# One transformer layer with attention, attention again and a routed FFN: setup traffic spread out, a second unit's masks copied by ScalarE, new instruction orders

### What is the reference?

```python
mod = silu(c) @ wmod                          # shifts, scales and gates of each batch
h = layernorm(x) * (1 + ca) + sa
x = x + ga * causal_attention(h @ W + b)      # "a": one head of 128
h = layernorm(x) * (1 + cb) + sb
h = h + attn(rmsnorm(h, g1))                  # "f", "q": 16 query heads, 4 key heads of 64, rope, causal
y = rmsnorm(h, g2)                            # "t": the token routing
vals, idx = top_k(y @ router_w + router_b, 2)
# a token's place among its expert's tokens, counted over all batches, has to be under 512,
# otherwise it is dropped there and y itself is taken in place of the expert's output
m = max(kept experts of the token)
out = x + gb * (h + sum_k softmax(vals)[k] * (expert_m(y) if kept[k] else y))
# expert(y) = gelu((y @ w2) * (y @ w1)) @ w3
```

### What does the change do?

- The second unit's masks are copied into the banks by ScalarE too (before: the third unit's alone). The four TensorE mask matmuls of that unit go.
- All five orders are new.
- Zero writes: the first quarter of the table is issued ahead of the gates, the others in pieces of a twelfth of the rest behind the spreads of the reciprocals of batches 0 to 2; the first sendings each wait for their own quarter.
- The loads of x tiles 1 and 2 go behind the weights of the projections; the expert weights are loaded one expert at a time, behind the stores of batches 0 to 7.
- ScalarE parts the halves of the heads ahead of its first `a_qk` and copies the rope tables at its first `a_ta` (before: all at its first `f_xrT`).
- For the last batch, the row's base is formed as gate times h plus x, with the term of the score added by VectorE.
- ScalarE runs one Gelu on a scratch value ahead of the loop over blocks; the first block's row number is read ahead of the wait for the scatters.

```diff
-MASKED_BY_COPY = (2,)
+MASKED_BY_COPY = (1, 2)
...
 PE_ORDER = """
-    q_T10< q_V21<< q_V20<< q_S2< q_R0< a_xnT> q_T00< q_T01< t_rank<< a_pva f_q1< a_qk> f_q2< t_wo1< a_va> q_T03<
-    t_wo0< a_sa> q_T11< q_R1< q_S0 q_R2< q_T12< f_q3< f_v< t_xfT< q_V0< t_logits< q_T21< q_T22< f_xrT q_T20<
-    q_S1 a_ta> q_T23< q_V1< t_cum< f_k q_T02 f_q0 q_T13
+    q_T11<< q_T22<< q_V0<< t_xfT<< f_q3<< q_T20<< t_logits<< q_V1<< a_va t_cum<< q_T21<< q_T02< q_R2<< f_xrT<
+    q_S1< a_ta q_T00< q_T23<< a_xnT> a_pva t_rank<< q_V20<< q_V21<< f_k< f_q0< a_qk> q_T01< f_v< q_T03< a_sa>
+    q_S2< q_R0< f_q1< t_wo1< t_wo0< q_T10< q_T13< q_T12< f_q2< q_S0 q_R1<
 """
...
 ACT_ORDER = """
-    a_sq<< q_c10<< q_c13<< q_b0<< a_xnT q_c00<< q_c01<< q_e20<< q_e21<< a_qk q_e22<< q_e23<< a_xr<< t_sq<<
-    q_c03<< q_b1<< q_c11<< a_ea q_b2<< q_e02< q_c12<< q_e01< f_v<< t_xfT<< q_e00< q_e03< q_c21<< q_c20<< f_xrT<
-    t_gexp<< q_c22<< a_ta q_c23<< q_e11< q_e12< q_e13< q_e10< q_c02< q_k23< q_k21< q_k22< q_k20<
+    f_xrT< q_c21<< q_c02< a_ta q_c00< q_c23<< a_xnT> q_e10< q_e11< q_e12< q_e13< q_k22< q_k21< a_qk> q_k23<
+    q_k20< q_c01< q_c03< a_sq< f_v< a_ea> q_b0< q_e21< q_e23< q_e22< q_e20< q_c13< q_c10< a_xr< q_c12< t_sq<
+    q_b1< q_c11< q_e02 q_e03 q_c22< t_xfT< q_e01 q_e00 q_k12 q_c20< q_k11 q_k13 q_k10 t_gexp< q_b2<
 """
...
-            for n in range(1, XIN):
-                load_x(n)
             sp.dma_start(g1_col[:, :], g1.rearrange("(p a) -> p a", a=1)).then_inc(s_wf, 16)
...
             sp.dma_start(wqk_loaded[:, 0:HQ, :], wq.rearrange("c (h d) -> c h d", h=HQ)).then_inc(s_wf, 16)
+            for n in range(1, XIN):
+                load_x(n)
...
-            for e in range(E):
+            def load_expert(e):
...
+            sp.wait_ge(s_zeros, 1)
+            zero_part(0, 0, E)
             sp.wait_ge(s_xfzero, 1)
             for n in range(2):
                 load_gate(n)
-            sp.wait_ge(s_zeros, 1)
-            zero_part(0)
...
-                    if n == XIN:
-                        zero_part(1)
-                    elif n == XIN + 1:
-                        zero_part(2)
-                        zero_part(3)
...
+                    piece = 4 * n + SPREADS.index(part)
+                    if piece < 4 * (ZERO_PARTS - 1):
+                        zero_part(1 + piece // 4, E // 4 * (piece % 4), E // 4)
...
+                    if n < E:
+                        load_expert(n)
...
+            first = sp.value_load(blk_row[0:1, 0:1], min_val=0, max_val=DUMP - P)
             for k in range(2):
                 sp.wait_ge(s_scat[k], 16 * NBATCH // 2 * NT)
...
+                if item == "a_ta" and n == 0:
+                    pe.wait_ge(s_halves, 3)
+                    rope_tables()
                 if item == "f_xrT" and n == 0:
                     pe.wait_ge(s_wf, LOADED_F)
                     pe.wait_ge(s_halves, 6)
-                    rope_tables()
...
                 elif item == "a_qk":
+                    if n == 0:
+                        part_halves()
...
+            act.wait_ge(s_scored, NBATCH - 1)
+            nc.scalar.activation(squares3[:, 0, 0:1], squares3[:, 0, 0:1], ACT.Gelu)
             act.wait_ge(s_tab, 1)
...
+                elif item == "t_base" and n == NBATCH - 1:
+
+                    pool.wait_ge(s_gate[k], 16 * (n // 2 + 1))
+                    pool.wait_ge(s_xf, n + 1)
+                    gate = xf[k][:, :, R_GATE:R_GATE + D]
+                    base = xf[k][:, :, R_BASE:R_BASE + D]
+                    nc.gpsimd.tensor_tensor(base, h[:, :, :], gate, ALU.mult).then_inc(s_pbase, 1)
+                    nc.gpsimd.tensor_tensor(base_tmp[:, :, :], xf[k][:, :, 0:D], gate, ALU.mult).then_inc(s_pbase, 1)
+                    pool.wait_ge(s_pbase, 3 * n + 2)
+                    nc.gpsimd.tensor_tensor(base, base_all[:, 2 * n:2 * n + 2, :], base, ALU.add).then_inc(s_pbase, 1)
...
-                    if n == 0:
-                        pool.wait_ge(s_zeroed, 16 * ZERO_PARTS)
+                    if n < ZERO_PARTS:
+
+                        pool.wait_ge(s_zeroed[n], 16 if n == 0 else 16 * 4)
...
+                        for i in range(NT):
+                            last = stt(xf[k][:, i, R_BASE:R_BASE + D], base_tmp[:, i, :], drop_score[:, i:i + 1],
+                                       xf[k][:, i, R_BASE:R_BASE + D], ALU.mult, ALU.add)
+                        last.then_inc(s_base, 1)
```

More of the change, by code:

```diff
@@ L89 @@
 PE_ORDER = """
-    q_T10< q_V21<< q_V20<< q_S2< q_R0< a_xnT> q_T00< q_T01< t_rank<< a_pva f_q1< a_qk> f_q2< t_wo1< a_va> q_T03<
-    t_wo0< a_sa> q_T11< q_R1< q_S0 q_R2< q_T12< f_q3< f_v< t_xfT< q_V0< t_logits< q_T21< q_T22< f_xrT q_T20<
-    q_S1 a_ta> q_T23< q_V1< t_cum< f_k q_T02 f_q0 q_T13
+    q_T11<< q_T22<< q_V0<< t_xfT<< f_q3<< q_T20<< t_logits<< q_V1<< a_va t_cum<< q_T21<< q_T02< q_R2<< f_xrT<
+    q_S1< a_ta q_T00< q_T23<< a_xnT> a_pva t_rank<< q_V20<< q_V21<< f_k< f_q0< a_qk> q_T01< f_v< q_T03< a_sa>
+    q_S2< q_R0< f_q1< t_wo1< t_wo0< q_T10< q_T13< q_T12< f_q2< q_S0 q_R1<
 """
 DVE_ORDER = """
-    q_m13<< q_m10<< q_o1<<< t_cum<<< a_xn f_k<< f_q0<< t_keep<<< q_o21<<< q_o20<<< t_score<<< q_m20<< q_m23<<
-    t_rank<<< q_m21<< q_r1<< a_pva< q_m22<< f_q1<< a_x2< f_q2<< a_va a_st> t_wo<< a_sa t_row<<< q_r2<< q_m02<
-    t_xf<< q_m01< q_m00< f_q3<< q_m03< q_o0<< t_logits<< t_top<< a_ln2< q_m11< q_r0< q_m12<
+    q_m01<< q_m00<< q_o0<<< f_q3<<< t_logits<<< t_top<<< q_o1<<< a_va< t_cum<<< t_keep<<< t_score<<< q_m10<<
+    q_m11<< q_m12<< q_m13<< a_pva< t_rank<<< q_o20<<< q_o21<<< q_r0<< f_k<< f_q0<< a_x2< a_st> a_sa q_m21<<
+    q_m23<< f_q1<< q_m22<< q_m20<< t_row<<< q_r1<< t_wo<< a_ln2< f_q2<< a_xn> q_m02< t_xf<< q_m03< q_r2<<
 """
 ACT_ORDER = """
-    a_sq<< q_c10<< q_c13<< q_b0<< a_xnT q_c00<< q_c01<< q_e20<< q_e21<< a_qk q_e22<< q_e23<< a_xr<< t_sq<<
-    q_c03<< q_b1<< q_c11<< a_ea q_b2<< q_e02< q_c12<< q_e01< f_v<< t_xfT<< q_e00< q_e03< q_c21<< q_c20<< f_xrT<
-    t_gexp<< q_c22<< a_ta q_c23<< q_e11< q_e12< q_e13< q_e10< q_c02< q_k23< q_k21< q_k22< q_k20<
+    f_xrT< q_c21<< q_c02< a_ta q_c00< q_c23<< a_xnT> q_e10< q_e11< q_e12< q_e13< q_k22< q_k21< a_qk> q_k23<
+    q_k20< q_c01< q_c03< a_sq< f_v< a_ea> q_b0< q_e21< q_e23< q_e22< q_e20< q_c13< q_c10< a_xr< q_c12< t_sq<
+    q_b1< q_c11< q_e02 q_e03 q_c22< t_xfT< q_e01 q_e00 q_k12 q_c20< q_k11 q_k13 q_k10 t_gexp< q_b2<
 """
 POOL_ORDER = """
-    a_rstd2< f_q3<< a_rstd> f_k< f_q0< t_base<< f_q1< a_rms< t_rms< f_q2< s_send<
+    t_rms<<< f_q2<<< f_q3<<< t_base<<< f_k<< f_q0<< a_rstd2< f_q1<< a_rms<< s_send<< a_rstd>
 """
 SP_ORDER = """
-    q_w0<<< d_gate<<<< q_d2<<< q_w1<<< q_w20<<< q_w21<<< d_load>>> d_store<<<< q_d0<< q_d1<<
+    q_d2<<< d_gate<<<< q_w20<<< q_w21<<< d_load>>> q_d0<< q_w0<< d_store<<<< q_d1<< q_w1<<
 """
@@ L136, in ring_uses @@
             uses.append((item, n))
-    first = uses.index(("f_xrT", 0))
+    first = uses.index(("a_ta", 0))
     uses = uses[2:first] + uses[0:2] + uses[first:]
@@ L408, in adaln_layer @@
         s_ys = [sem(f"y_stored{k}") for k in range(YBUFS)]
-        s_zeroed = sem("tables_zeroed")
+        s_zeroed = [sem(f"rows_zeroed{k}") for k in range(ZERO_PARTS)]
         s_zeros = sem("zeros_ready")
@@ L520, in load_gate, with zero_part @@
                              .to_broadcast([P, NT, D])).then_inc(s_gate[n % 2], 16)
[L522 to L526, removed]
+            def zero_part(n, first, count):
+                sp.dma_start(xs_dram.rearrange("(e n p r) d -> p n e (r d)", e=E, n=ZERO_PARTS, p=P)
+                             [:, n, first:first + count, :],
+                             zeros[:, :].unsqueeze(1).to_broadcast([P, count, ROWS // ZERO_PARTS // P * ROW])
+                             ).then_inc(s_zeroed[n], 16)
+            sp.wait_ge(s_zeros, 1)
+            zero_part(0, 0, E)
             sp.wait_ge(s_xfzero, 1)
@@ L574, in _ @@
                 wait(sp, s_yb, j + 1 - XBUFS)
-                r = sp.value_load(blk_row[0:1, j:j + 1], min_val=0, max_val=DUMP - P)
+                r = first if j == 0 else sp.value_load(blk_row[0:1, j:j + 1], min_val=0, max_val=DUMP - P)
                 sp.dma_start(xb[j % XBUFS], xs_dram[bass.ds(r, P), :]).then_inc(s_xb[j % XBUFS], 16)
@@ L908, in _ @@
                 elif item == "a_ta":
+                    if n == 0:
+                        made(act, "f_tab", 0)
+                        emptied(nc.scalar.copy(rope[:, 1:3, :].rearrange("p a t -> p (a t)"), bank_of("f_tab", 0)[:, :]),
+                                "f_tab", 0)
+                        made(act, "f_tab", 1)
+                        emptied(nc.scalar.copy(rope[:, 0, :], bank_of("f_tab", 1)[:, 0:T]), "f_tab", 1)
                     made(act, "a_pva", n - 1)
@@ L1316, in _ @@
                     link(tt(score[:, :, :], score[:, :, :], kept_score[:, :, :], ALU.subtract))
-                    v.tensor_reduce(drop_score[:, :], score[:, :, :], AX_X, ALU.add).then_inc(s_scored, 1)
+                    last = v.tensor_reduce(drop_score[:, :], score[:, :, :], AX_X, ALU.add)
```

(9 more changed lines are left out.)

### What does the profiler show before the change?

How to read it: one execution, slowest core, us unless ns; L and a number is a source line. 1 busy time by engine, 2 the same in 40 slices (tenths; PEclk the granted TensorE clock), 3 DMA queues, 4 the chain that set the end, 5 groups by cost and what they waited for, 6 DMA issues and landing times.

```text
span 677.0 us, 18365 instructions
## 1 busy us (share of the span) xinstructions
PE 602.0 (89%) x5741; PEld 490.7 (72%) x5741; DVE 516.5 (76%) x1662; ACT 480.9 (71%) x1808; POOL 288.6 (43%) x428
## 2 busy tenths in 40 slices
PE   4628799999999999999999999999999998329993
PEld 2526677887878787978787878878777875329993
DVE  3428477798989888989898888989888753557883
ACT  1335598798989888888888888988887873006551
POOL 1215142344445454536373635444463511324774
PEclk9769799999999999999999999999999996759997
DMA  5899020203040303131221213030302213136720
GB/s 178 261 390 376 26 66 21 76 18 107 11 114 10 115 15 110 28 98 41 85 70 54 77 48 95 16 93 9 89 27 74 64 42 86 29 98 194 215 83 4
DMA packets 72382, 61.20 MB, mean 90 GB/s; under 512 B 6950, under 2 KB 66034, under 8 KB 72288
## 3 DMA queue, kind: packets, MB, share of 16 engines
q1 hardware_dynamic: 68992, 52.79, 26.4%
q0 software_dynamic: 3296, 7.25, 2.9%
HBM read 37.66 MB, written 24.02 MB: 91 GB/s over the span
## 4 chain that ended last, share of the span: by engine, by line
PE 77%; DVE 7%; ACT 7%; issue 4%; POOL 2%; DMA 1%; SPq 1%; POOLq 0%; ACTq 0%; DVEq 0%
PE scores L646 13%; PE ring L689 12%; PE ring L669 11%; PE ring L614 9%; PE ring L740 6%; PE scores L796 5%; ACT probs L856 4%; PE ring L804 3%; PE ring L699 2%; PE scores L640 2%; PE ring L730 2%; PE ring L711 2%; PE ring L751 1%; PE ring L716 1%; PE ring L675 1%
## 5 line engine op out<-in xcount | busy, mean ns | idle before, releaser
L856 ACT ACTIVATE probs<-scores,negmax 128x128 f32<-128x128 f32 (+1 forms) x512 | 210.0, 448 | 10.1 <-DVE negmax L1160 8.8
L1160 DVE TENSOR_REDUCE negmax<-scores 128x2 f32<-128x512 f32 (+1 forms) x192 | 124.7, 679 | 45.1 <-PE scores L646 45.1
L875 ACT COPY probsT<-ring 128x512 f32<-128x512 f32 x192 | 111.0, 602 | 17.0 <-PE ring L669 16.4
L856 ACT ACTIVATION_READ_ACCUMULATOR probs<-scores,negmax 128x1 f32 x512 | 119.3, 233 | 0.0
L669 PE MATMUL ring<-ident,probs 128*128 128x128 f32 x768 | 110.4, 278 | 3.3 <-ACT probs L856 2.8
L1008 POOL TENSOR_TENSOR qT<-turned 128x256 f32<-128x256 f32 x128 | 91.4, 734 | 47.8 <-DVE turned L1247 47.8
L646 PE MATMUL scores<-kT,qT 32*128 32x128 f32 (+1 forms) x2048 | 100.0, 339 | 1.9 <-ACT scores L868 1.9
L669 PEld LDWEIGHTS ring<-ident,probs 128*128 128x128 f32 x768 | 91.8, 145 | 10.6 <-issue 4.7
L646 PEld LDWEIGHTS scores<-kT,qT 32*128 32x128 f32 x2048 | 81.8, 191 | 23.7 <-issue 19.2
L689 PE MATMUL ring<-probsT,vtok 128*64 128x256 f32 (+1 forms) x640 | 95.4, 437 | 0.0
L614 PE MATMUL ring<-xrT,wqkv_sb 128*128 128x256 f32 x320 | 84.0, 387 | 0.0
(11 more groups left out here) (201 smaller groups left out, 1069.5 us busy)
## 6 DMA issues: line engine op xcount, KB each, us to landing
spread<-reciprocals_of_sums SPq DMA_DIRECT2D x128, 128.0 KB, 3.3
expert_rows<-zeros SPq DMA_DIRECT2D x4, 3104.0 KB, 16.8
h<-expert_rows SPq DMA_DIRECT2D x20, 194.0 KB, 2.7
base_all<-expert_rows SPq DMA_DIRECT2D x19, 194.0 KB, 2.7
mod_in<-modulation_rows SPq DMA_DIRECT2D x16, 192.0 KB, 3.4
w_sb<-in_L_ffn_w SPq DMA_DIRECT2D x24, 128.0 KB, 2.9
x_in<-in_L_attn_x SPq DMA_DIRECT2D x16, 128.0 KB, 3.0
xf<-modulation_rows SPq DMA_DIRECT2D x16, 128.0 KB, 5.5
```

Source lines behind the costliest of these rows:

```text
L856: last = nc.scalar.activation(probs[p][:, kv, m * nk:(m + 1) * nk], scores[kv][:, m * nk:(m + 1) * nk], ACT.Exp, bias=negmax[p][:, kv, m:m ...
L875: emptied(nc.scalar.copy(probsT[unit(u, n)[1]][:, kv, :], bank_of(f"q_T{u}{kv}", n)[:, :]), f"q_T{u}{kv}", n)
L1160: v.tensor_reduce(negmax[p][:, kv, 0:len(groups)], scores[kv][:, :].rearrange("p (g t) -> p g t", g=len(groups)), AX_X, ALU.max, negate=Tr ...
```

### What were the times without the change?

| | before |
|---|---|
| median of 3 runs | 676.67 us (676.24 to 677.87) |
| the profiled execution's own time | 678.8 us |
| its span in the profile | 677.0 us |
| granted TensorE clock, mean | 0.94 of full speed |
| PE busy | 602.0 us (89%) |
| DVE busy | 516.5 us (76%) |
| ACT busy | 480.9 us (71%) |
| POOL busy | 288.6 us (43%) |
| chain that ended last, by engine | PE 77%, DVE 7%, ACT 7%, issue 4% |
| DMA | 61.20 MB, mean 90 GB/s |

### What did the forecast say?

The prediction took TensorE, busy for 100.00 of 100 us, to bound the middle. It summed 676.7 - 9 (head) - 4 (middle) - 5 (tail) = 658.7 us and predicted 659 us, between 652 and 668.

### Did it help?

Slower: a run takes 5.2% more time than it did.

The changed kernel is slower: 711.53 us (710.39 to 715.89, 4 runs) against 677.25 us (676.24 to 677.87, 4 runs, one more than in the first table), a ratio of 1.052 with a 95% interval of 1.0471 to 1.0568. The profiled execution took 710.54 us, with a span of 708.7 us and a mean granted clock of 0.958.

The account below looks back on a forecast made before the run.

Parts of the forecast that it names:

- The middle: Middle batches: TensorE full, so only work taken from it counts; minus 4 us, new orders included.
- Head: Kernel start: spreading zero writes and expert weights and splitting early regains most of TensorE's 11.76 us idle; minus 9 us.
- The split: Head: split weights for the rope transposes are made at the first batch, inside a wait for TensorE; no separate size.
- The rope tables: Head: standing now in the first chain, they take about 2 us off the regained time.
- Masks: Middle: replacing four mask matmuls saves TensorE at most 7 us over 16 batches, half counted; ScalarE gains 35.5 us.
- The rival: Middle: ScalarE makes TensorE wait for second unit's masks, 2 us a batch, 32 us in all; 691 us, slower chance 0.04.
- Tail: Kernel end: last base on VectorE, Gelu wait gone, early block-row read, earlier score of batch 14; minus 5 us.

### Why was the prediction wrong?

The time is slower by 5%, where 2.7% faster was forecast.

**Main cause.** The change's new instruction orders, not its masks and not its traffic. With the old orders and old masks and all else of the change, the kernel took 661.83 us; with the new orders and the old masks it took 712.35 us, so the lists alone cost 50.5 us, and the changed kernel takes 711.53 us. The new orders make a batch 34.9 us long where it had been 32.0 us. More than half of that is one misplaced item: the transpose of the third unit's reciprocals stands in TensorE's list behind an item that waits for VectorE's routing, so it runs 6.2 us after its input is ready. The store to DRAM and the load back, 9 us together, then end after VectorE has come to the item that needs them. VectorE waited 22.7 us for them in 300 us of the trace. With that transpose and its copy placed earlier, and nothing else changed, the kernel took 684.97 us: 26.6 us of the 49.7 us between old and new orders. With the third unit scaled by the second unit's reciprocals, so that nothing waits for that trip, it took 684.33 us. The other 23 us are in the new lists too, since taking ScalarE's mask copies out as well did not bring them back (688.24 us), but the item was not found. The chain of waits there goes through ScalarE's squares for the second norm, which stand behind its exponentials; no run moved them.

**The step that failed.** The middle was forecast at minus 4 us: TensorE is full, so only its own work counts, half of its 7 us of mask matmuls would come back, and the new orders were taken as neutral within that. It measured plus 40.8 us from the first scores of batch 0 to those of batch 15. The forecast without this term, 676.7 less 9 less 5, is 662.7 us, and the kernel with the old orders took 661.83 us. "TensorE is full" was a reading of the old orders. With every engine strictly in list order, that full load was a property of the lists; changed lists needed a reading of their own, of each item against what it waits for, most of all the long trip through DRAM. The new lists had the evidence: in TensorE's the third transpose of reciprocals stands behind `t_cum`, the count of the chosen experts, and in VectorE's the two users of it come in the same turn.

**Head.** Forecast minus 9 us, of the 11.76 us for which TensorE stood idle. The first scores came 9.9 us earlier in the changed kernel, and 11.6 us earlier with the old orders. The mechanism was right in the main: the load of the x tile, which had taken 13.5 us with zero writes of 3.1 MB each under way, took 4.0 us. The split fits into the first wait: the matmul of the first attention behind it started at 18.11 us, against 17.68 us before, and that lag was there ahead of the split too (7.25 against 6.82 us). The expert weights were named as well, but the last of them landed 3.0 us after their issue, so the zero writes are the likelier part; no run changed one of these things alone. The rope tables were put at about 2 us; the chain has two copies of 0.75 us together. Over nine kernels with this head and various lists and masks the first scores came 7.6 to 13.3 us earlier, so that the term met its number within 1 us is partly luck.

**Masks.** The four copies do save about what the matmuls cost, once the late transpose is out of the way: with it placed earlier, a batch was 0.4 us shorter with the copies than with the matmuls, and the kernel 2.6 to 3.3 us faster. The four matmuls take 0.44 us a batch, and the forecast had counted on half of it. The saving does not come from a full TensorE, which was busy for 97% there, but from the chain of waits, in which the four matmuls stood. In the changed kernel itself they gave nothing that can be told from zero, 711.53 against 712.35 us, as TensorE was waiting anyway.

**The rival.** It was priced at 691 us: ScalarE makes TensorE wait for the second unit's masks in every batch. In the changed kernel this is not what happened: between 200 and 500 us TensorE has no wait for them. It does happen in the old orders: there the same copies made TensorE wait 1.5 us a batch and cost 18.0 us (679.86 against 661.83 us). The danger was real, but it was read from the wrong number, how full ScalarE is (29.6 us of a 32 us batch in the forecast; 86.35% of 32 us and 2.2 us of copies are 29.9 us). What decided was the 0.55 us between the last exponential (355.27 us) and the moment at which TensorE was ready for the second unit (355.82 us), into which 2.2 us of copies do not fit. The rival that came true, a loop through the reload of reciprocals, was not on the list.

**Tail.** Forecast minus 5 us. With the old orders it gave 4.5 us from the first scores of batch 15 to the end: 1.3 us up to the last score, 1.4 us from there to the first scatter, where about 2 us were forecast, and 1.7 us behind it, where 1.6 us were forecast. The last base costs 0.61 us behind its score instead of 3.0 us, and the 1.28 us load of ScalarE's table ahead of the first Gelu is out of the chain. In the changed kernel the new orders take this back, as the last batch pays for the same late transpose: its store and its loads, from 603.07 to 610.71 us, stand in the chain that ends the kernel. With that transpose placed earlier the stretch took 140.0 us instead of 145.5 us, as with the old orders (140.2 us).

### What carries over to other kernels?

When every engine runs a fixed list, "the bottleneck engine is full" holds for that list alone. Before new lists are trusted, follow each trip that leaves the engines (store, reload) from the item that makes the data to the item that uses it, and look at what stands ahead of each of its short steps: a 0.3 us transpose behind a wait cost 26.6 us here. And before work moves to an engine with free time, look at where in its list the work must stand; the gap in front of the waiting engine's item decided here, not the average load.

### What did the runs show of the hardware?

- The reload of reciprocals is slow for its size. In the changed kernel's chain of waits the store of 8 KB took 1.33 to 2.45 us to be complete, and the last of the four loads behind it (128 KB each) landed 3.42 to 5.68 us after it was issued. In one batch, with 2.20 and 4.73 us, the load of a gate, an x tile and modulation rows were under way; that these are the reason is not shown. With the old orders the same store had a median of 4.7 us from issue to landing; why is open.
- The Trainium skill, page "DMA: Bandwidth & Descriptors", section "Anatomy of one DMA — SWDGE (gpsimd) path", gives a fixed cost of about 2.0 us for one DMA issued by GpSimd, whatever its size. The stores here are issued by SyncE, which is another path; their 1.33 to 2.45 us lie around that figure.
- A load of 128 KB took 13.5 us from issue to landing while zero writes of 3.1 MB each were under way, and 4.0 us when one such write was just ending.
- A wait that the chain shows need not be worth its length: with POOL's rstd moved ahead of its sendings, VectorE's wait for it (8.1 us in 300 us) was gone, and the period stayed at 33.1 us.
